# A cross-network layer kernel: the order of six matmuls over two PSUM banks

### What does this kernel compute?

```
x: (1024, 39, 16); prev = x
for k in range(3):
    z = einsum('bmd,bhd->bdmh', x, prev).reshape(b, D, m * h)
    t = transpose(einsum('bdc,co->bdo', z, w[k]) + bias[k], (0, 2, 1))
    t = t / sqrt(sum(t * t, axis=(-2, -1)))      # per sample
    logit.append(t); prev = t
return sum(concatenate(logit, axis=1), axis=-1)  # (1024, 384)
```

### What was edited?

Both waits and all six matmuls of a group stay. Before, VectorE's bank had its wait and its three passes, then the other bank. Now the passes alternate, the other bank's first: wait for `products_ready`, POOL high, wait for `macs`, DVE high, POOL low, DVE low, POOL last, DVE last.

```diff
-                for e in (DVE, POOL):
-                    rows = slice((2 * h + e) * 128, (2 * h + e + 1) * 128)
-                    n = v * GROUPS + g
-                    slot = (EVEN_SLOT[n], n % ODD_SLOTS)[e]
-                    to = inner[e][slot][:, 0:w * UNITS]
-                    if e == DVE:
-                        wait(pe, macs, macs_by(i, max(
-                            m for m in range(-EVEN_SLOTS - 1, n) if EVEN_SLOT[m] == slot)))
-                    else:
-                        wait(pe, products_ready, i * PAIRS * GROUPS + n - ODD_SLOTS + 1)
-                    nc.tensor.matmul(to, ph[k][:, rows], high, start=True, stop=False)
-                    nc.tensor.matmul(to, ph[k][:, rows], low, start=False, stop=False)
-                    nc.tensor.matmul(to, pl[k][:, rows], high, start=False, stop=True).then_inc(inner_ready[e], 1)
+                n = v * GROUPS + g
+                slots = (EVEN_SLOT[n], n % ODD_SLOTS)
+                to = [inner[e][slots[e]][:, 0:w * UNITS] for e in (DVE, POOL)]
+                rows = [slice((2 * h + e) * 128, (2 * h + e + 1) * 128) for e in (DVE, POOL)]
+                wait(pe, products_ready, i * PAIRS * GROUPS + n - ODD_SLOTS + 1)
+                nc.tensor.matmul(to[POOL], ph[k][:, rows[POOL]], high, start=True, stop=False)
+                wait(pe, macs, macs_by(i, max(
+                    m for m in range(-EVEN_SLOTS - 1, n) if EVEN_SLOT[m] == slots[DVE])))
+                nc.tensor.matmul(to[DVE], ph[k][:, rows[DVE]], high, start=True, stop=False)
+                nc.tensor.matmul(to[POOL], ph[k][:, rows[POOL]], low, start=False, stop=False)
+                nc.tensor.matmul(to[DVE], ph[k][:, rows[DVE]], low, start=False, stop=False)
+                nc.tensor.matmul(to[POOL], pl[k][:, rows[POOL]], high, start=False, stop=True
+                                 ).then_inc(inner_ready[POOL], 1)
+                nc.tensor.matmul(to[DVE], pl[k][:, rows[DVE]], high, start=False, stop=True
+                                 ).then_inc(inner_ready[DVE], 1)
```

### What did one profiled run look like?

The page is one execution under the profiler, slowest core; times in us unless marked ns, Lnnn a source line. Parts: engine busy times, 40 slices in busy tenths (PEclk is TensorE's granted clock), DMA queues, the critical chain, the costliest instruction groups (busy, mean ns, idle before and its releaser), DMA issues.

```text
span 2388.7 us, 46833 instructions
## 1 busy us (share of the span) xinstructions
PE 2111.1 (88%) x8576; PEld 1598.3 (67%) x8576; DVE 2069.6 (87%) x6061; ACT 1575.3 (66%) x5388; POOL 1755.1 (73%) x1509
## 2 busy tenths in 40 slices
PE   4898889998889888898888999888988889898898
PEld 2666666666667666676666666666766667666676
DVE  4988889988889888898888898888988889888898
ACT  3666667666667666676666666666766667666677
POOL 2777778777777777687777877777777778777777
PEclk8999999999999999999999999999999999999999
DMA  6011111011110111100111101111011111011100
GB/s 164 12 26 35 33 35 32 5 35 33 35 35 5 31 34 35 35 21 16 35 33 35 33 4 34 33 35 35 12 25 35 33 35 28 9 35 33 35 4 2
DMA packets 56858, 72.88 MB, mean 31 GB/s; under 512 B 16865, under 2 KB 26706, under 8 KB 56690
## 3 DMA queue, kind: packets, MB, share of 16 engines
q1 hardware_dynamic: 56690, 71.44, 12.6%
HBM read 69.86 MB, written 1.57 MB: 30 GB/s over the span
## 4 chain that ended last, share of the span: by engine, by line
PE 34%; DVE 31%; issue 28%; DVEq 2%; POOL 2%; DMA 2%; SPq 0%; ACT 0%; POOLq 0%; ACTq 0%
DVE part L551 19%; PE inner L665 11%; PE inner L667 9%; PE inner L666 9%; DVE half L461 4%; PE acc L620 4%; DVE total L558 2%; DMA x<-x 2%; POOL wide L301 1%; DVEq L550 1%; DVE part L548 1%; DVE ssq L448 1%; PE acc L640 1%; DVE rroot L457 1%; DVE x L280 1%
## 5 line engine op out<-in xcount | busy, mean ns | idle before, releaser
L383 ACT ACTIVATE products<-inner,xrow 128x128 f32<-128x128 f32 x4992 | 1427.4, 372 | 728.6 <-PE inner L667 677.8
L551 DVE SCALAR_TENSOR_TENSOR part<-inner,xrow,part 128x128 f32<-128x128 f32 x4736 | 1309.5, 340 | 81.2 <-PE inner L667 61.8
L665 PE MATMUL inner<-wh,ph 128*128 128x512 f32 (+1 forms) x2560 | 1145.0, 447 | 230.1 <-DVE part L551 224.7
L301 POOL TENSOR_TENSOR wide<-wide,products 128x512 f32<-128x512 f32 (+1 forms) x768 | 990.3, 1300 | 263.5 <-ACT products L383 247.9
L666 PE MATMUL inner<-wl,ph 128*128 128x512 f32 (+1 forms) x2560 | 1014.3, 396 | 0.0
L667 PE MATMUL inner<-wh,pl 128*128 128x512 f32 (+1 forms) x2560 | 1013.4, 396 | 0.0
L665 PEld LDWEIGHTS inner<-wh,ph 128*128 128x128 f32 x2560 | 497.7, 194 | 460.3 <-DVE part L551 356.1
L666 PEld LDWEIGHTS inner<-wl,ph 128*128 128x128 f32 x2560 | 498.8, 195 | 130.6 <-issue 52.0
L667 PEld LDWEIGHTS inner<-wh,pl 128*128 128x128 f32 x2560 | 496.2, 194 | 101.7
L301 POOL TENSOR_TENSOR wide<-products 128x512 f32<-128x512 f32 x256 | 328.6, 1284 | 311.6 <-ACT products L383 300.6
L620 PE MATMUL acc<-x,w0s 117*128 117x512 f32 (+1 forms) x448 | 230.3, 597 | 23.0 <-DVE x L280 22.9
(11 more groups left out here) (33 smaller groups left out, 671.6 us busy)
## 6 DMA issues: line engine op xcount, KB each, us to landing
x<-x SPq DMA_DIRECT2D x64, 546.0 KB
x<-x SPq DMA_DIRECT2D x32, 468.0 KB
xa<-x SPq DMA_DIRECT2D x32, 234.0 KB
xrow<-xr SPq DMA_DIRECT2D x64, 78.0 KB, 4.7
ws<-w SPq DMA_DIRECT2D x8, 512.0 KB, 15.0
out<-outb SPq DMA_DIRECT2D x96, 16.0 KB, 1.4
ws<-w SPq DMA_DIRECT2D x2, 448.0 KB, 14.6
w0s<-w0a SPq DMA_DIRECT2D x1, 351.0 KB
```

The lines of the kernel that those rows point to most:

```text
L301: nc.gpsimd.tensor_tensor(sum_, before, products[:, (v * GROUPS + g) % PRODUCT_SLOTS, cols], ALU.add).then_inc(adds, 1)
L383: ins = nc.scalar.activation(products[:, n % PRODUCT_SLOTS, cols], inner[POOL][n % ODD_SLOTS][:, cols], ACT.Copy, scale=xrow[layer - 1][:, ...
L551: ins = nc.vector.scalar_tensor_tensor(sum_, source, scalar, sum_, ALU.mult, ALU.add)
L665: nc.tensor.matmul(to, ph[k][:, rows], high, start=True, stop=False)
```

### What were the times without the change?

| | |
|---|---|
| time, median of 3 runs | 2384.27 us (2380.91 to 2386.13) |
| span of the profiled execution | 2388.7 us |
| mean granted TensorE clock, share of full speed | 0.962 |
| PE (TensorE matmul) busy | 2111.1 us, 88% |
| DVE (VectorE) busy | 2069.6 us, 87% |
| ACT (ScalarE) busy | 1575.3 us, 66% |
| POOL (GpSimd) busy | 1755.1 us, 73% |

### What was expected?

The prediction took the kernel to swing between VectorE and TensorE as the limit. About 20 us of starving plus 12 us of TensorE stops, 32 us at most likely overlaps, taken as 28 us, gave 2412 us, range 2390 to 2442.

### Faster or slower?

Slower: a run takes 0.82% more time than it did.

The change makes the kernel slower: 2405.1 us (2399.78 to 2407.09) against 2383.85 us of the kernel before, measured beside it. The ratio is 1.0082, with a 95% interval of 1.0065 to 1.0098. TensorE's clock is not the reason: its mean granted share is no lower after than before.

A forecast was written before the change was run, and what follows sets the result against it.

The forecast's parts named there:

- the terms that made up the sum: VectorE's longer starves, about 20 us, and TensorE's stops for ScalarE's bank, 12 us; together 32 us, taken as 28 us.
- Alternating banks has nothing to speed up.: In TensorE's group of six matmuls, spacing is already constant from bank to bank: 0.226 us each, 1.36 us a group.
- VectorE gets its bank 0.68 us later and loses about 20 us by starving.: At switches from starving VectorE back to VectorE as limit, each loses about 0.45 us; 44 switches cost about 20 us.
- ScalarE's bank loses slack: Where TensorE limits, one extra ScalarE job of 0.64 us stops TensorE about 0.39 us; once per tile costs 12 us.
- The way to the other side: Where TensorE restarts after VectorE, ScalarE's earlier bank gains twice per tile: about 2365 us; faster by over 0.2%, chance 0.10.
- GpSimd's chain sets the ends of pairs: Condition for the faster case: GpSimd's chain behind ScalarE's bank sets pair ends, giving two gains of 0.23 to 0.45 us per tile.

### Why the forecast held, though not for its reasons

The main cause of the 21 us: a 32-column output product on VectorE ran into a GpSimd add and lasted 0.99 us instead of 0.18, and the end of this product sets when the next tile begins. It ended 0.54 us later in each tile (59.21 against 58.67 us after the tile's start), which gives 30 x 0.54 = 16 us of the 21. In the two profiled executions, 13.6 us apart, the 30 tiles of the loop are 16.6 us longer with the change and the first tile is 3.9 us shorter; why the medians are 21 us apart is not traced further. With the product moved two places earlier in VectorE's order (two of the 39 fields of a pair), where no add runs, the kernel with alternating passes took 2353.42 us and the one without took 2364.66 us: without the collision the change is a gain of 11 us. With the product one place later and no matmul moved, so that it ran into an add, the kernel took 2432.02 us.

- **Forecast: slower, 2412 us, 2390 to 2442.** Measured 2405.1 us. Direction and range held, but by another way: the terms that made up the sum were not what cost the time, so that the number came near is luck.
- **"Alternating banks has nothing to speed up."** This held: five spacings took 1.15 us after and 1.13 us before.
- **VectorE gets its bank 0.68 us later and loses about 20 us by starving.** The starving came, 138.5 us against 61.8, in 249 waits against 87. The step from it to the end of the kernel failed: the loss did not come from starving. With the passes alternating but VectorE's bank first, VectorE starved 136.1 us in 253 waits, and the kernel took 2389.22 us, only 3 us more than the kernel before beside it (2385.85 us). Two things swallow the lateness. In the middle of a tile VectorE has small operations that wait for GpSimd anyway: `half<-quot,rroot` at 40 us of the tile started 0.69 us later and took 0.33 instead of 1.25 us (averages). Behind the output product, the next tile's start is set by that product and not by VectorE's last sums. With the load of x issued ahead of the store in both kernels that second cover is gone, and the starving behind the product costs 0.35 us a tile: an estimate of 11 us of the 35 us then between them (2272.51 against 2237.41 us).
- **ScalarE's bank loses slack, 0.25 us instead of 0.70 us, and TensorE stands still for about 12 us.** This failed: TensorE's matmuls sat idle for ScalarE for 1.3 us in 3 waits in all. Its weight loads waited 48.4 us in 183 waits for ScalarE, but mostly beside running matmuls, and the matmuls behind them began only some 5 us later in sum.
- **The way to the other side: ScalarE gets its bank 0.23 to 0.45 us earlier, 2365 us.** ScalarE's earlier bank had both signs. The earlier GpSimd add is what hit the output product: with VectorE's bank first, and so ScalarE's as late as before, the product lasted 0.18 us again. Out of the add's way, the changed kernel is 1.3% faster than before, though most of that comes from the product's earlier place (the kernel before gains 0.8% by the same move). That GpSimd's chain sets the ends of pairs is not shown.
- **What the forecast did not look at** was VectorE's short operations, SyncE's order and the idle time "issue" ahead of a tile's first product (161.5 us in the waits of before). It left the stall at the tile's start out of the sum. In fact SyncE stores the output product, then loads 1.8 MB of the next tile's x, and VectorE's next round begins only when that load is nearly done: 14.7 us after the product's end in six kernels (these two, and four with the product or the passes moved) whose tiles differ by up to 2.45 us. With the load issued ahead of the store, the kernel before took 2237.41 us instead of 2387.96, and VectorE's idle time there fell from 5.6 to 2.0 us.

What VectorE waits for at that jump is, by the timing, its own code behind the x load. With the load moved away, a packet of code began 1.04 us after VectorE's jump, whichever the order of the passes; with the load running it began 3.5 to 4.6 us after, in six kernels; and VectorE went on 2.1 to 2.4 us behind the packet in all eight. Why the packet comes late, behind the load in a queue or by the load's traffic, is not shown. The Trainium skill, in "Runtime: NRT & Kernel Launch", section Instruction fetch mechanics, states that a taken branch out of the window held forces a fetch by DMA before execution goes on. The trace agrees: VectorE stalls at each jump, on average 2.0 to 6.0 us, depending on whether the x load is running.

### What carries over to other kernels?

When engines are coupled this closely, ask of a reorder not only who waits longer, but which short operations change places with which long ones on a shared resource, and find the one event that the next round of the loop hangs on. A constant distance between two events over several variants (here 14.7 us) finds it faster than any sum of waits. A store that waits for a late result should not stand ahead of a load that could have gone earlier on the same in-order queue.

### What did the runs show of the hardware?

- A VectorE operation with two operands in SBUF that arrived during a GpSimd operation waited here until that operation ended: the output product's 0.18 us became 0.99 to 1.11 us in three kernels, and in the changed kernel it ended 0.04 us after the add. The Trainium skill states in "SBUF — State Buffer", section Who interferes with whom, that a VectorE instruction with two SBUF inputs contends with a GpSimd instruction that reads SBUF. The trace agrees. The products of `inner` (PSUM) with a scalar kept their 0.34 us beside the same adds.
- With no load in the way, VectorE's jump back left it idle for 2.0 us (load ahead of the store, matmuls as before) and 2.8 us (the same, passes alternating); with the x load running, 5.6 and 6.0 us. The 2.0 and 2.8 us are one stall: counted from the start of the last sum, which lasts 1.25 us in the one and 0.47 us in the other, the next tile begins after 3.26 and 3.30 us.
- The mean granted TensorE clock rose from 0.962 to 0.995 with the load moved, where TensorE's standstill of some 4 to 5 us in each tile is gone. After such a standstill (4.60 us, up to 1228.44 us) the kernel before shows a granted clock of 0.50 (1.2 GHz) from 1228.5 to 1231.5 us and 1.00 (2.4 GHz) from 1232 to 1300 us. With the load moved it is 1.00 from 200 to 2200 us.
